# The scan's input rows of the last group: stored three times over, and read from a row of its own by each state

## The diff under test

For the last group alone, `xn` goes to HBM three times: the eight rows of a time step are followed by the same eight, twice (`xw_d`, 24 rows of 4 KB for each step). The load of a step takes eight consecutive rows for state d from row d on, so its partition (d, k) holds batch (d + k) mod 8, where before it was batch k. The coefficients are stored three times too and read with the same shift (`raww_d`, one row more for each state), by three DMAs of one coefficient each instead of one of all three. A second mask sums the shifted partitions to the right batch. All waits on the stores and loads count the further DMAs.

```diff
+LAST, COPIES = NB // GB - 1, 3
+
+def stores(n):
+    return n + (COPIES - 1) * max(n - LAST * GB, 0)
...
+        xw_d = nc.dram_tensor("xw_d", (T // BT, 4, 4, COPIES * GB, CI), f32, kind="Internal").ap()
+        raww_d = nc.dram_tensor("raww_d", (DS * (COPIES * GB + 1), 3, T), f32, kind="Internal").ap()
...
                 if t == 0:
-                    sp.wait_ge(s_xst, 64 * GB * (g + 1))
+                    sp.wait_ge(s_xst, 64 * stores(GB * (g + 1)))
...
-                src = xn_d[g, t // BT, t % 4, t // 4 % 4][None, :, :].broadcast_to([DS, GB, CI])
+                if g == LAST:
+                    rows24 = xw_d[t // BT, t % 4, t // 4 % 4]
+                    src = bass.AP(rows24.tensor, rows24.offset, [[CI, DS], [CI, GB], [1, CI]])
+                else:
+                    src = xn_d[g, t // BT, t % 4, t // 4 % 4][None, :, :].broadcast_to([DS, GB, CI])
                 sp.dma_start(xb[buf][:], src).then_inc(s_xb[buf], 16)
...
                         for q in range(4):
-                            sp.dma_start(xn_d[g, :, q, :, b, :], xn_tok[q::4, :]).then_inc(s_xst, 16)
+                            if g < LAST:
+                                sp.dma_start(xn_d[g, :, q, :, b, :], xn_tok[q::4, :]).then_inc(s_xst, 16)
+                            else:
+                                for copy in range(COPIES):
+                                    sp.dma_start(xw_d[:, q, :, GB * copy + b, :], xn_tok[q::4, :]).then_inc(s_xst, 16)
...
-                        sp.dma_start(raw_d[g, :, b], raw[:]).then_inc(s_rst, 16)
+                        if g < LAST:
+                            sp.dma_start(raw_d[g, :, b], raw[:]).then_inc(s_rst, 16)
+                        else:
+                            for copy in range(COPIES):
+                                dst = raww_d[0:DS * COPIES * GB].rearrange("(d r) c t -> d r c t", d=DS)[:, GB * copy + b]
+                                sp.dma_start(dst, raw[:]).then_inc(s_rst, 16)
...
-                    sp.dma_start(zb[:], xn_d[g, k].rearrange("q r b c -> (q r b) c")).then_inc(s_xnl, 16)
+                    if g < LAST:
+                        src = xn_d[g, k].rearrange("q r b c -> (q r b) c")
+                    else:
+                        src = xw_d[k, :, :, 0:GB].rearrange("q r b c -> (q r) (b c)")
+                    sp.dma_start(zb[:], src).then_inc(s_xnl, 16)
...
-                        sp.dma_start(cf[e % 2][:], raw_d[g, :, :, :, BT * k:BT * k + BT].rearrange("d b c t -> (d b) c t")).then_inc(s_cf[e % 2], 16)
+                        if g < LAST:
+                            sp.dma_start(cf[e % 2][:], raw_d[g, :, :, :, BT * k:BT * k + BT].rearrange("d b c t -> (d b) c t")).then_inc(s_cf[e % 2], 16)
+                        else:
+                            for c in range(3):
+                                src = raww_d.rearrange("(d r) c t -> d r c t", d=DS)[:, 0:GB, c, BT * k:BT * k + BT]
+                                sp.dma_start(cf[e % 2][:, c, :], src).then_inc(s_cf[e % 2], 16)
...
-                        mask[:, :, None, :].to_broadcast([P, 4, 4, 32]), ALU.mult).then_inc(s_cbd, 1)
+                        (mask_w if e >= LAST * GB else mask)[:, :, None, :].to_broadcast([P, 4, 4, 32]), ALU.mult).then_inc(s_cbd, 1)
...
+    arrays["mask_w"] = (np.arange(32)[None, None, :] == GB * np.arange(4)[None, :, None] + (row // GB + row) % GB).astype(np.float32)
```

More of the change, by code:

```diff
@@ L88, in build @@
         mask = sb("mask", [P, 4, 32])
+        mask_w = sb("mask_w", [P, 4, 32])
         cvec = sb("cvec", [P, CM, 7])
@@ L228, in build @@
         s_out = sem("result_stored")
-        MISC = 8
+        MISC = 9
         block = ctx.enter_context(nc.Block())
@@ L245, in _ @@
             for dst, name in ((cond_t, "cond_t"), (cvec[:], "cvec"), (w_x[:], "w_x"), (w_xdt, "w_xdt"), (w_dt, "w_dt"),
-                              (small[:], "small"), (ident[:], "ident"), (mask[:], "mask")):
+                              (small[:], "small"), (ident[:], "ident"), (mask[:], "mask"), (mask_w[:], "mask_w")):
                 sp.dma_start(dst, a[name]).then_inc(s_misc, 16)
@@ L315, in one @@
                         if k == 0:
-                            sp.wait_ge(s_rst, 16 * GB * (g + 1))
+                            sp.wait_ge(s_rst, 16 * stores(GB * (g + 1)))
                         if e >= 2:
@@ L485, in inner @@
                     if m:
-                        act.wait_ge(s_xst, 64 * m)
+                        act.wait_ge(s_xst, 64 * stores(m))
                     for hh in range(2):
@@ L496, in coefficients @@
                     act.wait_ge(*filled("coefT", c))
-                    act.wait_ge(s_rst, 16 * c)
+                    act.wait_ge(s_rst, 16 * stores(c))
                     nc.scalar.activation(raw[:, 0:2, :], chunks(bank["ps2"][0:DS, 0:2 * T], 2), ACT.Copy)
@@ L604, in derived @@
                     par = e % 2
-                    dve.wait_ge(s_cf[par], 16 * (e // 2 + 1))
+                    dve.wait_ge(s_cf[par], 16 * (e // 2 + 1 + 2 * max(e // 2 + 1 - LAST * GB // 2, 0)))
                     nc.vector.memset(cum[par][:, 0:1], 1.0)
```

## The program it belongs to

```python
xr, gate = jnp.split(x @ W_in.T, 2, axis=-1)          # 1024 channels each
xc = silu(causal_conv(xr + t_emb))
xn = layer_norm(xc) * ln_g + ln_b
Bm, Cm, dt = jnp.split(xn @ W_xproj.T, 3, axis=-1)    # 16 states each
Ad = 1.0 + tanh(dt @ W_dt.T + b_dt) * 0.01 * A
Bd = Bm * jnp.minimum(jnp.linalg.norm(xn, axis=-1, keepdims=True), 1.0)
def step(h, inputs):                                  # h: batch x 16 states x 1024 channels
    ad, bd, xt, ct = inputs
    h = jnp.clip(h * ad[:, :, None] + bd[:, :, None] * xt[:, None, :], -10.0, 10.0)
    return h, jnp.einsum('bd,bdh->bh', ct, h)         # 128 steps, one after the other
y = ys + D * xn
x = x + y * silu(gate) @ W_out.T
```

## The kernel as it stood

| | |
|---|---|
| time, median of 3 runs | 2245.18 us (2242.28 to 2249.01) |
| profiled execution: its time / the span of its profile | 2244.72 us / 2242.9 us |
| busy share of TensorE, VectorE, ScalarE, GpSimd | 87%, 75%, 52%, 25% |
| mean granted TensorE clock | 0.947 |
| packets of the DMA engines | 127,873, 369.97 MB |
| HBM read / written | 333.21 MB / 34.34 MB |
| loads of scan rows | 512 of 512 KB |

### One profiled run, no edit

One profiled execution on the slowest core, in us unless ns is written; L12 is line 12 of the kernel. 1 busy time (PEld: TensorE's weight loads), 2 busy tenths in 40 slices (PEclk: granted clock), 3 DMA queues, 4 the chain that ended last, 5 costly groups with the idle time before them and its releaser, 6 DMA issues.

```text
span 2242.9 us, 36862 instructions
## 1 busy us (share of the span) xinstructions
PE 1960.3 (87%) x13872; PEld 1364.0 (61%) x13872; DVE 1683.2 (75%) x2838; ACT 1158.1 (52%) x2411; POOL 560.0 (25%) x486
## 2 busy tenths in 40 slices
PE   8687888889999999999999999999999977676776
PEld 7577777776666666666666666666667642222222
DVE  0355546568889888888888888888888787777674
ACT  2133334336666555555555666566556554555543
POOL 0111121122322333222222222332232222212121
PEclk9998999899999999999999999999999998888888
DMA  6010011137676767677776666676766678999995
GB/s 253 29 34 30 30 56 32 30 80 195 185 197 181 192 179 191 178 190 189 189 186 176 190 174 181 185 199 185 193 179 186 173 200 220 241 242 237 230 237 143
DMA packets 127873, 369.97 MB, mean 165 GB/s; under 512 B 27072, under 2 KB 28096, under 8 KB 126800
## 3 DMA queue, kind: packets, MB, share of 16 engines
q1 hardware_dynamic: 127696, 367.61, 61.6%
HBM read 333.21 MB, written 34.34 MB: 164 GB/s over the span
## 4 chain that ended last, share of the span: by engine, by line
PE 56%; issue 18%; DVE 14%; ACT 8%; POOL 3%; DMA 1%; SPq 0%; POOLq 0%; ACTq 0%; DVEq 0%
PE pi L800 18%; PE pa L800 10%; PE pa L923 8%; PE pa L807 5%; DVE ring L599 5%; PE py L896 4%; PE ps L793 4%; DVE xc L684 4%; PE ps L877 2%; ACT xc L476 2%; ACT prob L457 2%; PE ps L848 2%; PE ps L825 2%; PE pa L781 2%; DVE x_t L653 1%
## 5 line engine op out<-in xcount | busy, mean ns | idle before, releaser
L599 DVE CUSTOM_DVE_ANT_0 ring<-ring,xb,top 128x1024 f32<-128x1024 f32 x512 | 734.4, 1434 | 55.5 <-ACT xb L432 44.5
L432 ACT ACTIVATE xb<-xb,bq 128x1024 f32<-128x1024 f32 x512 | 585.9, 1146 | 316.9 <-DMA xb<-xn_d 273.0
L896 PE MATMUL py<-ring,c_bd 128*32 128x512 f32 x2048 | 278.4, 666 | 125.8 <-DVE ring L599 125.8
L800 PE MATMUL pi<-xn_t,w 128*128 128x128 f32 x2048 | 266.4, 294 | 27.0 <-DVE xn_t L622 24.8
L800 PEld LDWEIGHTS pi<-xn_t,w 128*128 128x128 f32 x2048 | 261.7, 210 | 40.2 <-DVE xn_t L622 27.5
L355 POOL TENSOR_TENSOR prob<-prob,rinv 128x512 f32<-128x512 f32 x128 | 134.2, 1052 | 600.4 <-DVE rinv L646 600.4
L684 DVE SCALAR_TENSOR_TENSOR xc<-xr,cvec,xc 128x128 f32<-128x128 f32 x768 | 261.3, 406 | 0.5 <-ACT xc L476 0.5
L923 PE MATMUL pa<-w_out,z_t 128*128 128x512 f32 x512 | 247.9, 632 | 0.2 <-ACT z_t L436 0.2
L896 PEld LDWEIGHTS py<-ring,c_bd 128*32 128x32 f32 x2048 | 57.6, 115 | 268.7 <-issue 177.3
L457 ACT ACTIVATE prob<-ps,nmax 128x128 f32<-128x128 f32 x512 | 177.7, 356 | 2.3 <-DVE nmax L641 2.3
L923 PEld LDWEIGHTS pa<-w_out,z_t 128*128 128x128 f32 x512 | 99.9, 205 | 125.4 <-issue 125.4
(11 more groups left out here) (126 smaller groups left out, 2955.2 us busy)
## 6 DMA issues: line engine op xcount, KB each, us to landing
xb<-xn_d SPq DMA_DIRECT2D x512, 512.0 KB, 5.5
xn_d<-xn_tok SPq DMA_DIRECT2D x128, 128.0 KB
zb<-xn_d SPq DMA_DIRECT2D x32, 512.0 KB, 5.3
x_tok<-in_x SPq DMA_DIRECT2D x32, 256.0 KB, 2.6
s_res<-in_cond SPq DMA_DIRECT2D x32, 256.0 KB, 4.4
s_res<-in_x_t SPq DMA_DIRECT2D x32, 256.0 KB, 8.1
x_d<-thg SPq DMA_DIRECT2D x128, 64.0 KB
x_o<-x_d SPq DMA_DIRECT2D x32, 256.0 KB, 4.8
```

The lines of the kernel that those rows point to most:

```text
L432: nc.scalar.activation(xb[buf][:], xb[buf][:], ACT.Copy, scale=bq[e % 2][:, s:s + 1]).then_inc(s_u, 1)
L599: nc.vector._custom_dve(bass.dve_ops.TENSOR_ADD_SAT, out=ring[:, entry(j, s), :], in0=ring[:, entry(j, s - 1), :], in1=xb[step % XBUF][:], ...
L800: last = nc.tensor.matmul(bank[BANK[name]][:, P * m:P * m + P], weights[:, k, col + P * m:col + P * m + P], src[:, k, :], start=(k == 0), ...
L896: last = nc.tensor.matmul(py[32 * col:32 * col + 32, H * half:H * half + H], c_bd[j % 2][:, s, :], ring[:, entry(j, s), H * half:H * half ...
```

## Measured

Change in run time: +1.1%.

The changed kernel takes 2269.37 us (median of 4 runs, 2265.83 to 2275.63) against 2243.73 us: a ratio of 1.0114, with a 95% interval of 1.0084 to 1.0143. It is slower by 1.1%; faster by 2% was forecast, and the time lies outside the range.

The account below looks back on a forecast made before the run. The prediction took the row loads to bound the last group's scan: 2245 us before, minus 54 for faster steps, plus 8 for further stores, gives 2199, stated as 2200 us, range 2165 to 2256.

Parts of the forecast that it names:

- The loads bound the last stretch: Scan of the last group: row loads fill all 16 DMA engines, share 0.98 at 238 GB/s, a step taking 2.52 us.
- Shared rows are the brake: Last group's scan loads: 16 readers at the same 4 KB row hold the rate to 243 GB/s, against 393 for distinct rows.
- At 340 GB/s a step takes 2.1 us, which gives back 54 us: Last group's scan: faster loads stop binding, VectorE is next, and a step falls from 2.52 to 2.1 us over 128 steps.
- 1 us a batch for the stores, 8 us in all: Storing the last group's eight batches: 1 MB more each, 4 us of DMA time, of which 1 us was charged.
- The strongest way to the other side: Whole kernel: 4 KB packets cost the same whatever rows they read, only added costs remain, about 2257 us; slower had 0.17.

## Looking back

### Why the prediction was wrong

**The main cause of the slowdown: each batch of the last group puts twelve stores instead of four in one burst ahead of a row load of the scan, and the scan waits for that load.** SyncE needs 7.4 us instead of 2.5 to issue them, and ScalarE gets the load behind them 15.6 us after the first store instead of 10.6. Over the eight iterations concerned the scaling waits 97 us for its loads instead of 51, and these iterations take 480.9 us instead of 453.4. That is 27.5 us; the scan behind them gave back 6.6, and the two profiled executions are 21.1 us apart, the medians 25.6. That the burst is the cause is shown by letting the eight further stores follow singly, each behind a row load: with the same issues and bytes the kernel took 2247.0 us against 2242.9, where the change takes 2269.4. The 4.2 us that are left were not taken apart; the further coefficient stores and loads are in them.

**Issuing alone is enough to hold the load up, and fewer issues do not free it.** Eight further stores a batch with almost no bytes, on the kernel before, cost 21 us by themselves (2263.7 against 2242.7 us). The three copies written by four wider stores, with no further issue, made it 2285.0 us; whether by their bytes or by their form is not shown. Issuing and moving go on at the same time, so what they cost does not add up, and how the change's own delay of 5 us a batch divides between them was settled in part only: of the eight iterations, the last two lost 14.5 us with the further issues alone and 12.3 with the change, the first six 7.3 and 15.1.

**"The loads bound the last stretch": right.** The DMA engines were full there (share 0.98 at 238 GB/s), and a load of the same size that was read faster made the kernel 28 us faster. What the rate of a load sets is the time until it lands, and that is one part of a round: in 200 us of this stretch SyncE waited 144 us, ahead of its 80 row loads, for a step to set a load buffer free.

**"Shared rows are the brake": this step failed, and with it the gain.** It was inferred from the weight loads at the start, which read distinct rows and moved 393 GB/s at a full share, against 243 here. Those loads differ from the scan's in more than sharing, and the difference that counted was another. All 128 rows different, but read as 16 runs of eight rows: 2242.9 us, no change. One row read by all 128 partitions, as a pattern of 128 repeats: 2216.8 us, 28 us faster. The reads of the change alone, with no further stores: 2239.3 us, at most 0.27% faster. What slows this load is the form of its source pattern, 16 x 8 rows, and the change kept that form. The profile after says so directly: 242 GB/s at a share of 0.97, landing after 6.2 us, as before. Whether rows are shared made no difference in either form: in the old one, 128 different rows took 0.9999 of the time before (2242.9 us); in the new one, 128 different rows took 0.9875 of it (2214.1 us) and one row 0.9874 (2216.8 us).

Why the form matters was not tried further. The traces show one more difference: SyncE takes 0.52 us to issue the load as 16 x 8 rows and 0.32 as 128 rows. The Trainium skill, on the page "DMA: Bandwidth & Descriptors", section "The descriptor swizzle", says of a 128-partition transfer that it is split so that each DMA engine writes partitions of one SBUF port. A split by 16 runs of eight neighbouring partitions would not follow that pattern, which would fit what was measured; no run here shows which engine writes which partitions.

**"At 340 GB/s a step takes 2.1 us, which gives back 54 us": over-sized even where the loads did become faster.** With one row for all partitions the engines moved 263 GB/s at a share of 0.78, so 337 at a full one, just the rate assumed; yet seven blocks of 16 steps took 253.4 us, 253.4/112 = 2.26 us a step, and the gain was 28 us. At that rate the engines had room, but each load still took 4.8 us to land, and ScalarE idled 79 of 200 us waiting for loads. The forecast took VectorE's busy time of 1.88 us plus small bubbles for the new step, and left out the round: with four buffers a load goes out only when the step four before it is done, and SyncE waited 158 of these 200 us for that. Landing, scaling and step are 4.8 + 1.15 + 1.34 = 7.3 us, so four steps can't take less than that: 1.8 us a step, an estimate from the rows of this run, before any other work of ScalarE and VectorE comes between. That the round sets the 2.26 us is argued from these rows; no run gave the loads more buffers.

**"1 us a batch for the stores, 8 us in all": a mis-sized term.** It measured 27.5/8 = 3.4 us a batch. The forecast saw that the stores stand ahead of a load on the one queue, priced their bytes at 4 us a batch, and let a quarter of that reach the scan: the DMA engines idle 31%, loads go out three steps ahead, and TensorE is the fuller engine. Three things were off. The time SyncE needs to issue eight more stores, 4.9 us a batch, was not counted at all. The idle share is an average over an iteration, and the burst does not come spread over it: the load behind the stores reached ScalarE 8.1 us after its issue, where the forecast took the 6.2 us of the last stretch and the median from 1300 to 1800 us is 4.7. And TensorE is the fuller engine in six of the eight iterations only: these lost 2.5 us each, the last two, in which it was busy for 74 of 100 us, 6.2 each.

**The strongest way to the other side, about 2257 us, was the way it went:** packets that cost the same whatever rows they read, and the stores left over. Only its price was 12 us too low: it held the same 8 us for the stores, where 27.5 were lost, and it left no room for the 6.6 us that came back behind them. The 4 us that it adds beyond these 8, for the further coefficient loads, are not worked out there, and no run measured them by themselves.

### What to carry to other kernels

Price a DMA that is added to a queue by what stands behind it: the issue time (0.6 us each here) and the bytes can both delay the next load, and an idle share averaged over the stage does not absorb a burst. Stores that are not urgent can go out one at a time behind the loads that are: that took some 21 of the 26 us off. And before a slow load is put down to where it reads, vary the address and the form of the access one at a time: a run that changed both looked like proof of the wrong cause.

### What the runs showed of the hardware

From 1950 to 2150 us, where loads of 512 KB into 128 partitions are most of what is moved, the DMA engines moved 236 to 243 GB/s at a share of 0.95 to 0.98 when the loads' source pattern was 16 x 8 rows of 4 KB, whether those were eight, 23 or 128 different rows. With a pattern of 128 rows it was 263 to 265 GB/s at a share of 0.78 to 0.81, whether all the rows were different or all the same. SyncE issued such a load in 0.52 us in the first form and in 0.32 in the second.

The stores, 128 KB or 512 bytes each, mostly took SyncE 0.55 to 0.65 us to issue. Stores that wrote three copies each took 1.0 to 1.5 us, and the row loads right behind them 0.7 to 2.1 us instead of 0.5.
